# Norm roots by tile, new engine orders and a reworked start in a six-layer windowed-attention kernel

### Which function is being tuned?

```python
def attn_layer(x, Wqkv, qs, ksc, Wo):
    q, k, v = jnp.split(x @ Wqkv, 3, -1)          # per head of 64
    q = l2norm(q) * qs
    k = l2norm(k) * ksc
    q = q * cos * scale + rotate_half(q) * sin * scale
    k = k * cos / scale + rotate_half(k) * sin / scale
    return local_attention(q, k, v) @ Wo          # window 32, looks one window back
def ffn_layer(x, g, bln, W1, b1, W2, b2):
    a, gate = jnp.split((layernorm(x) * g + bln) @ W1 + b1, 2, -1)
    return a * gelu(gate) @ W2 + b2
...
h1 = einsum('eth,efh->etf', layernorm(x), ctx)
x = x + tanh(g_xattn) * einsum('etf,efh->eth', gelu(h1) * h1, ctx)
y = layernorm(x)
for i in range(6):
    y = attn_layer(shift_tokens(y), ...) + y
    y = ffn_layer(shift_tokens(y), ...) + y
x = x + tanh(g_ffn) * y
```

### Which lines change?

The q and k norms are clamped and rooted for each tile of 128 tokens (four chunks) instead of for both tiles at once. The order of the calls in every engine's `step` is new, and one value chunk changes places with a rotated one in `CHUNKS`. At the start, the loads of `ident`, the gates and the context stand in another order, two products go ahead of the wait for the tanh, five matmuls of zeros run on TensorE, waits ahead of the first step move into the first uses, `PW` is zeroed first, `QS` has memory of its own, and the rotary tables of layers 1 to 5 are made inside the steps, one layer ahead. ScalarE's table set for Ln and Exp is loaded ahead of the first step.

```diff
-CHUNKS = [..., (0, 4), (0, 5), (1, 4), (1, 5), (1, 1), (1, 2), (1, 3)]
+CHUNKS = [..., (0, 4), (0, 5), (1, 4), (1, 1), (1, 5), (1, 2), (1, 3)]
+WARM = 5
 # sync
-            for i in range(4):
+            sp.dma_start(X1[:, quarter(0), :], x_v[:, quarter(0), :]).then_inc(x_in[0], 16)
+            sp.dma_start(ident[:, :], c_ident).then_inc(ident_in, 16)
+            for i in range(1, 4):
                 sp.dma_start(X1[:, quarter(i), :], x_v[:, quarter(i), :]).then_inc(x_in[i], 16)
-            sp.dma_start(ident[:, :], c_ident).then_inc(ident_in, 16)
-            ... both gates
 # tensor
+            pe.wait_ge(warm_in, 1)
+            for _ in range(WARM):
+                mm(KB[0][:, :], T1[:, 0, 0:P], T1[:, 0, :], start=True, stop=True)
-            pe.wait_ge(const_in, 16 * 3)
-            pe.wait_ge(f_x1, NB)
-            pe.wait_ge(bf_done, 2)
             def step(n):
-                turn(n - 2, 7)
-                qkv(n - 1, 7)
-                sims(n - 2, 1, 1)
-                sims(n - 2, 1, 2)
-                sims(n - 2, 1, 3)
-                qkv(n - 1, 8)
-                qkv(n - 1, 9)
-                ffn_in_mm(n - 4, 0)
-                qkv(n - 1, 10)
-                ffn_in_mm(n - 4, 1)
-                attend(n - 3, 1, 0)
-                qkv(n - 1, 11)
-                attend(n - 3, 1, 1)
-                ffn_in_mm(n - 4, 2)
-                project(n - 3, 0)
-                qkv(n, 0)
-                project(n - 3, 1)
-                turn(n - 1, 0)
-                qkv(n, 1)
-                turn(n - 1, 1)
-                turn(n - 1, 2)
-                qkv(n, 2)
-                turn_xs(n - 3)
-                sims(n - 1, 0, 0)
-                turn(n - 1, 3)
-                qkv(n, 3)
-                turn(n - 1, 4)
-                sims(n - 1, 0, 1)
-                sims(n - 1, 0, 2)
-                sims(n - 1, 0, 3)
-                turn(n - 1, 5)
-                turn(n - 1, 6)
-                qkv(n, 4)
-                ffn_out_mm(n - 4)
-                turn_xn(n - 3)
-                attend(n - 2, 0, 0)
-                sims(n - 1, 1, 0)
-                attend(n - 2, 0, 1)
-                qkv(n, 5)
-                qkv(n, 6)
+                turn(n - 1, 2)
+                qkv(n, 0)
+                turn(n - 1, 3)
+                sims(n - 1, 0, 0)
+                project(n - 3, 1)
+                qkv(n, 1)
+                sims(n - 1, 0, 1)
+                sims(n - 1, 0, 2)
+                sims(n - 1, 0, 3)
+                qkv(n, 2)
+                turn(n - 1, 4)
+                turn(n - 1, 5)
+                turn_xs(n - 3)
+                qkv(n, 3)
+                turn(n - 1, 6)
+                ffn_out_mm(n - 4)
+                qkv(n, 4)
+                attend(n - 2, 0, 0)
+                sims(n - 1, 1, 0)
+                attend(n - 2, 0, 1)
+                sims(n - 1, 1, 1)
+                qkv(n, 5)
+                qkv(n, 6)
+                turn(n - 1, 7)
+                turn_xn(n - 3)
+                qkv(n, 7)
+                sims(n - 1, 1, 2)
+                sims(n - 1, 1, 3)
+                attend(n - 2, 1, 0)
+                qkv(n, 8)
+                qkv(n, 9)
+                ffn_in_mm(n - 3, 0)
+                ffn_in_mm(n - 3, 1)
+                attend(n - 2, 1, 1)
+                qkv(n, 10)
+                qkv(n, 11)
+                ffn_in_mm(n - 3, 2)
+                turn(n, 0)
+                turn(n, 1)
+                project(n - 2, 0)
 # in qkv
+                if n == 0 and i < 2:
+                    pe.wait_ge(f_x1, NB - 1 + i)
 # scalar
+            ... both gates' loads behind the first quarter of the context
+            act.preload_act_table_set("natural_log_exp_and_others")   # ahead of the steps
-            def roots(m):
+            def roots(m, t):          # roots(n - 1, 0) opens the step, roots(n - 1, 1) in its first half
-                act.wait_ge(ss_clamped, m + 1)
-                act.preload_act_table_set("natural_log_exp_and_others")
-                f(RC[:, :, :, :], RC[:, :, :, :], ACT.Ln).then_inc(norms, 1)
+                act.wait_ge(ss_clamped, 2 * m + t + 1)
+                if t == 1:
+                    act.preload_act_table_set("natural_log_exp_and_others")
+                f(RC[:, t, :, :], RC[:, t, :, :], ACT.Ln).then_inc(norms, 1)
                 ...
 # vector: conditioning
+            quarter_stats(0)
+            quarter_stats(1)
+            quarter_in(0)
+            quarter_stats(2)
+            quarter_in(1)
+            quarter_stats(3)
+            product(0)
+            quarter_in(2)
+            product(1)
+            quarter_in(3)
             dve.wait_ge(tanh_done, 1)
-            for b in range(NB + 3):
+            for b in range(2, NB + 3):
 # vector: step
-                inverse_sums(n - 2, 1)     # first
-                gated(n - 4, 0)
-                gated(n - 4, 1)
+                inverse_sums(n - 1, 1)     # at the end
+                gated(n - 3, 0)
+                gated(n - 3, 1)
+                turned(n - 1, 0)
                 ...
 # gpsimd
-            for l in range(1, DEPTH):
-                tables(l)
             def step(n):
-                scale(n - 1, 3)
                 scale(n - 1, 4)
                 scale(n - 1, 5)
                 ...
+                clamp(n, 0)                # after add(n, 3)
                 ...
-                clamp(n)
+                clamp(n, 1)                # after add(n, 5)
                 add(n, 6)
+                if n % NB == 2 and n // NB + 1 < DEPTH:
+                    tables(n // NB + 1)
-            def clamp(n):
+            def clamp(n, t):
-                pool.wait_ge(sq_summed, 8 * n + 8)
-                ts(RC[:, :, :, :], SSQ[:, :, :, :], 1e-24, None, ALU.max).then_inc(ss_clamped, 1)
+                pool.wait_ge(sq_summed, 8 * n + 4 * t + 4)
+                ts(RC[:, t, :, :], SSQ[:, t, :, :], 1e-24, None, ALU.max).then_inc(ss_clamped, 1)
```

More of the change, by code:

```diff
@@ L32 @@
 QK_SCALE = 8.0
-CHUNKS = [(0, 0), (0, 1), (0, 2), (0, 3), (1, 0), (0, 4), (0, 5), (1, 4), (1, 5), (1, 1), (1, 2), (1, 3)]
+CHUNKS = [(0, 0), (0, 1), (0, 2), (0, 3), (1, 0), (0, 4), (0, 5), (1, 4), (1, 1), (1, 5), (1, 2), (1, 3)]
 ROPES = [c for c in CHUNKS if c[1] < 4]
@@ L72, in flamingo_kernel @@
         mask = sb("mask", [P, TILES, 2 * WIN])
+        QS = sb("QS", [P, DEPTH, 2 * DH])
         cosc = sb("cosc", [P, TILES * 2 * DH])
@@ L116, in flamingo_kernel @@
         Y = V[:, 2, :, :].rearrange("p t n -> p (t n)").rearrange("p (k d) -> p k d", d=D)
-        QS = QT[:, 0:3, :].rearrange("p a n -> p (a n)").rearrange("p (l n) -> p l n", l=DEPTH)
         XCT = [OTS[:, 2 * i:2 * i + 2, :].rearrange("p a n -> p (a n)") for i in range(2)]
@@ L143, in flamingo_kernel @@
         tab_done = sem("tab_done")
+        warm_in = sem("warm_in")
         f_stats = sem("f_stats")
@@ L252, in _ @@
         def _(sp):
-            for i in range(4):
+            sp.dma_start(X1[:, quarter(0), :], x_v[:, quarter(0), :]).then_inc(x_in[0], 16)
+            sp.dma_start(ident[:, :], c_ident).then_inc(ident_in, 16)
+            for i in range(1, 4):
                 sp.dma_start(X1[:, quarter(i), :], x_v[:, quarter(i), :]).then_inc(x_in[i], 16)
-            sp.dma_start(ident[:, :], c_ident).then_inc(ident_in, 16)
-            sp.dma_start(gates[:, 0:1], wide(g_xattn.rearrange("(a n) -> a n", a=1), 0, P)).then_inc(gates_in, 16)
-            sp.dma_start(gates[:, 1:2], wide(g_ffn.rearrange("(a n) -> a n", a=1), 0, P)).then_inc(gates_in, 16)
             sp.dma_start(QS[:, :, 0:DH], wide(q_scale.rearrange("(a l) d -> a l d", a=1), 0, P)).then_inc(scale_in, 16)
@@ L483, in sims @@
                     if m == 0 and t == 0:
+                        pe.wait_ge(bf_done, 2)
                         for a in range(2):
@@ L619, in _ @@
             f = act.activation
-            for i in range(4):
+            act.dma_start(CTX[:, quarter(0), :], ctx_v[:, quarter(0), :]).then_inc(ctx_in[0], 16)
+            act.dma_start(gates[:, 0:1], wide(g_xattn.rearrange("(a n) -> a n", a=1), 0, P)).then_inc(gates_in, 16)
+            act.dma_start(gates[:, 1:2], wide(g_ffn.rearrange("(a n) -> a n", a=1), 0, P)).then_inc(gates_in, 16)
+            for i in range(1, 4):
                 act.dma_start(CTX[:, quarter(i), :], ctx_v[:, quarter(i), :]).then_inc(ctx_in[i], 16)
@@ L655, in _ @@
             f(identb[:, :], ident[:, :], ACT.Copy).then_inc(bf_done, 1)
+            act.preload_act_table_set("natural_log_exp_and_others")
             def step(n):
-                square(n - 1, 5)
+                roots(n - 1, 0)
                 exps(n - 2, 1)
+                evac_v(n - 1, 3)
                 gelu(n - 4, 0)
+                gelu(n - 4, 1)
+                evac_o(n - 3, 1)
                 square(n - 1, 6)
-                gelu(n - 4, 1)
+                premask(n - 1, 0)
+                evac_turned(n - 1, 0)
                 square(n - 1, 7)
-                evac_o(n - 3, 1)
```

(79 more changed lines are left out.)

### Where does the old version spend its time?

One profiled execution on the slowest core, in us unless ns is written; L12 is line 12 of the kernel. 1 busy time (PEld: TensorE's weight loads), 2 busy tenths in 40 slices (PEclk: granted clock), 3 DMA queues, 4 the chain that ended last, 5 costly groups with the idle time before them and its releaser, 6 DMA issues.

```text
span 1490.8 us, 54535 instructions
## 1 busy us (share of the span) xinstructions
PE 1436.3 (96%) x23106; PEld 973.6 (65%) x23106; DVE 1358.4 (91%) x2280; ACT 1099.9 (74%) x1762; POOL 1154.6 (77%) x1158
## 2 busy tenths in 40 slices
PE   6779999999999999999999999999999999999986
PEld 5346666666666666666666666666666666666665
DVE  7689999999999999999999999999999999999963
ACT  4467777777777777777777777777777877777762
POOL 3867887788788778878878887887888788778850
PEclk9889999999999999999999999999999999999998
DMA  7011211121122112112211311211131121112112
GB/s 219 1 28 29 47 38 29 28 55 43 43 62 65 29 29 66 47 43 60 52 29 28 84 43 43 62 37 29 42 84 43 43 50 34 29 29 55 29 32 52
DMA packets 50602, 70.39 MB, mean 47 GB/s; under 512 B 9396, under 2 KB 24248, under 8 KB 50360
## 3 DMA queue, kind: packets, MB, share of 16 engines
q1 hardware_dynamic: 47816, 64.28, 18.7%
q10 hardware_dynamic: 2544, 2.62, 0.6%
HBM read 18.64 MB, written 1.05 MB: 13 GB/s over the span
## 4 chain that ended last, share of the span: by engine, by line
PE 91%; DVE 3%; POOL 2%; ACT 2%; issue 1%; DMA 1%; SPq 0%; POOLq 0%; DVEq 0%; ACTq 0%
PE KB L443 34%; PE TQ L474 12%; PE M L544 10%; PE TQ L528 10%; PE SP L496 10%; PE M L581 9%; PE M L594 4%; POOL T L1100 1%; PE M L565 1%; PE M L557 1%; DMA gates<-in_g_ffn 1%; ACT SQ L771 0%; PE SP L350 0%; DVE T L910 0%; DVE T L913 0%
## 5 line engine op out<-in xcount | busy, mean ns | idle before, releaser
L443 PE MATMUL KB<-Wqkv,YF 128*128 128x512 f32 x1152 | 594.0, 612 | 13.6 <-DVE T L913 12.1
L1089 POOL TENSOR_TENSOR T<-T 128x512 f32<-128x512 f32 x384 | 482.8, 1274 | 143.2 <-DVE T L913 143.0
L1100 POOL TENSOR_TENSOR T<-T,RN 128x512 f32<-128x512 f32 x384 | 390.6, 1044 | 18.4 <-ACT RN L702 18.3
L910 DVE TENSOR_TENSOR T<-KB,TA 128x512 f32<-128x512 f32 x384 | 261.1, 680 | 17.8 <-ACT SQ L771 13.6
L771 ACT ACTIVATE SQ<-KB 128x512 f32<-128x512 f32 x384 | 228.8, 596 | 52.2 <-PE KB L443 43.8
L913 DVE TENSOR_TENSOR T<-KB,TB 128x512 f32<-128x512 f32 x384 | 261.0, 680 | 0.0
L1075 POOL TENSOR_TENSOR PB<-PB,RS 128x1024 f32<-128x1024 f32 x96 | 182.7, 1903 | 88.4 <-DVE RS L966 88.4
L443 PEld LDWEIGHTS KB<-Wqkv,YF 128*128 128x128 f32 x1152 | 189.2, 191 | 91.2 <-issue 55.5
L924 DVE TENSOR_REDUCE SSQ<-SQ 128x8 f32<-128x512 f32 x384 | 244.1, 667 | 0.7 <-ACT SQ L771 0.7
L474 PEld LDWEIGHTS TQ<-ident,T 128*128 128x128 f32 x1536 | 179.4, 142 | 99.9 <-issue 76.3
L474 PE MATMUL TQ<-ident,T 128*128 128x128 f32 x1536 | 224.7, 279 | 5.3 <-POOL T L1100 3.8
(11 more groups left out here) (76 smaller groups left out, 1656.1 us busy)
## 6 DMA issues: line engine op xcount, KB each, us to landing
PW<-PT SPq DMA_DIRECT2D x336, 128.0 KB
Wqkv<-in_L_ffn_Wqkv SPq DMA_DIRECT2D x15, 512.0 KB, 4.4
Wo<-in_L_ffn_Wo SPq DMA_DIRECT2D x6, 512.0 KB, 5.1
PW<-PT SPq DMA_DIRECT2D x48, 64.0 KB
W<-in_L_ffn_W SPq DMA_DIRECT2D x6, 341.0 KB
Wqkv<-in_L_ffn_Wqkv ACTq DMA_DIRECT2D x3, 512.0 KB, 9.5
T<-in_ctx ACTq DMA_DIRECT2D x4, 256.0 KB, 6.9
X<-in_x SPq DMA_DIRECT2D x4, 256.0 KB, 6.2
```

The source lines that it names most:

```text
L443: mm(KB[i % 2][:, :], YF[:, n % NB, t * P:(t + 1) * P], Wqkv[:, layer(n) % 2, c * CH:(c + 1) * CH], start=True, stop=True).then_inc(chunk_ ...
L910: tt(T1[:, (8 * n + i) % T1S, :].rearrange("p (k d) -> p k d", k=HPC), raw.rearrange("p (k d) -> p k d", k=HPC), wide(TA[:, layer(n):layer ...
L1089: tt(v, v, T2[:, (8 * n + i) % T2S, :], ALU.add).then_inc(added, 1)
L1100: tt(v, v, wide(r.rearrange("p (h a) -> p h a", a=1), 2, DH), ALU.mult).then_inc(qk_ready, 1)
```

### What were the times without the change?

| what | value |
|---|---|
| median of three runs | 1487.21 us (1487.13 to 1491.44) |
| profiled execution, its own time | 1492.59 us |
| its span in the trace | 1490.8 us |
| granted TensorE clock, mean | 0.989 |
| TensorE busy | 1436.3 us (96%) |
| VectorE busy | 1358.4 us (91%) |
| GpSimd busy | 1154.6 us (77%) |
| ScalarE busy | 1099.9 us (74%) |

### Faster or slower?

Run time went down by 1.4%.

| what | before | after |
|---|---|---|
| median | 1489.30 us (4 runs, 1487.13 to 1491.44) | 1470.65 us (4 runs, 1468.57 to 1471.29) |
| ratio | | 0.9863, 95% interval 0.9845 to 0.9882 |
| profiled execution, its own time | 1492.59 us | 1468.57 us |
| its span | 1490.8 us | 1466.7 us |
| granted TensorE clock, mean | 0.989 | 0.996 |

The change makes the kernel 18.65 us faster by the medians. The two profiled executions are 24 us apart: before's is slower than its four runs, after's is the fastest of its four.

A forecast was written before the change was run, and what follows sets the result against it. The prediction took TensorE to bound the middle and latency the two ends; 1487.2 us less 5 (steps), 4 (start), 3 (fill) and 3 (drain) gave 1472 us, range 1458 to 1488.

The forecast's parts named there:

- Leaving the tiled stretches five times instead of six nets 0.1 us a step, 5 us in all: Middle steps on TensorE: fewer exits from small tiled products to larger work save 0.1 us a step, 5 us over 48.
- The start gives 4 us: Before the first qkv: earlier loads, products ahead of the tanh wait and the dropped common wait give about 4 us.
- The fill gives 3 us by earlier turns: Filling of the pipeline: roots by tile release first turns before the whole batch's sums are in, giving 3 us.
- The drain gives 3 us: Draining, 18.5 of 66 us idle: roots by tile and a shorter remainder after the last qkv give 3 us.
- The tables inside the steps fall on an engine with slack: Inside the steps: later layers' tables land on an engine with slack; no term in the sum.
- Roots by tile release the turns: Filling: roots by tile let the first turns start before the whole batch's sums are in; the fill's 3 us.
- VectorE without slack makes it slower: Each step: VectorE's new order waits beyond its slack, adding perhaps 0.5 us, about 1496 us; slower by over 0.3% had 0.12.

### Why was the prediction right in its total and wrong in its terms?

The forecast was 1472 us, 15 us faster, and the measured times were 1470.65 us and 18.65 us faster. The main cause of the gain is the new orders of the engines together with the norm roots by tile: alone, on the old conditioning, they took the kernel from 1491.47 to 1474.02 us (ratio 0.9893, 0.9872 to 0.9914). They work at the two ends of the pipeline: in the profiles of this pair the fill of the first three batch-layers fell from 80.0 to 69.5 us and the rest from the last batch-layer's first chunk from 93.9 to 88.0, while the 44 even steps between took 1275.9 and 1276.0. Step by step:

- "Leaving the tiled stretches five times instead of six nets 0.1 us a step, 5 us in all": this step failed. The usual even step takes 28.89 us before and 28.87 us after. The exits themselves came out near the estimate, 0.95 us a step where before they cost 1.03. But I counted exits to full-array work only, and not the changes among small products: the sims now stand in five groups instead of four, with four changes between sims and attend instead of two, and take 3.03 us a step instead of 2.96. The Trainium skill, "TensorEngine Tiling (Array Packing)", section "Key Properties", says that a change of tiling mode, not just of tile, drains TensorE. Sims use 64 x 32 weights and attend 64 x 64, so by that rule their alternation costs too, and the trace agrees in kind with the 0.07 us; no run changed this alternation alone. The even stretch gave 3.1 us in the profiled pair, by fewer late steps (before had steps of 29.71 and 30.49 us, after none above 29.2), but nothing with the new orders alone.
- "The start gives 4 us": right in kind, too small. The first qkv chunk starts 6.8 us earlier in the profiled pair (34.2 for 41.0 us), and 5 to 6 us earlier against three other runs with the old conditioning (39.2 to 39.9). Of that the five matmuls of zeros give 0.1 us: without them it starts at 34.3. With them the first transposes take 0.27 us instead of 0.42, but the conditioning then waits for the last constant until 18.8 us and for GpSimd's tables and root behind it until 21.7 us.
- "The fill gives 3 us by earlier turns": right in kind, too small. It gave 8.7 us. TensorE was idle 17.0 us in the fill before and 12.6 after. Before, the chain ran through the clamp of all eight chunks, which came behind a 1.90 us norm in GpSimd's order, through ScalarE's 1.28 us table load to the roots, the scale and the first turn (TensorE's waits for a scale: 2.0 us before, 0.2 after; for VectorE's rotation: 12.1 and 10.1). And with the gaps the clock fell to the 1.2 GHz level for about 7 and 10 us. I saw a clock of 0.84 in the fill and gave it no term. With the old orders and useless matmuls in those waits, the clock in the fill rose from 0.87 to 0.98 and the fill fell from 80.0 to 76.2 us; the change has 71.3. By that run 3.8 us came back with the clock, and the other 4.9 us go with the shorter waits; which of the moved calls shortened them no run isolates.
- "The drain gives 3 us": right in direction, and its size isn't settled. From the very last qkv chunk to the end before took 69.0 us and the change 63.9; two more runs with the old orders and the new start took 69.6 and 67.4. But the change without its zeros, the same there, took 69.5 us at a clock of 0.86, and the new orders alone 63.5 at 1.00. A part of this term is the clock that an execution happens to get.
- "The tables inside the steps fall on an engine with slack": false by itself. With the old orders GpSimd was 77% busy and yet without slack in the loop: with the new start and tables inside its steps that kernel took 1494.19 us (ratio 1.0021, 1.0007 to 1.0035), each table call costing 1.65 us (steps of 30.54 us for 28.89). With the tables ahead again the ratio was 0.9977 (0.9959 to 0.9994). With the new orders the steps behind the tables take at most 29.1 us.
- "Roots by tile release the turns": only together with the rest. Put alone into the old orders, with tile 0's scales ahead of the norm, they made the kernel 4.0% slower (1549.39 us, every even step 30.2 us or more). The two fill steps did fall, from 30.0 and 29.9 to 28.7 and 28.5 us. But in the even steps the chain then ran through three scales (3.01 us) and the norm ahead of tile 1's clamp, and behind it through the table load and the root.
- "VectorE without slack makes it slower" did not happen. VectorE was busy 27.57 us in a step of 29.14 us after, and TensorE had no gap there.

The sum came out near by luck: a term of 5 us for which the usual step shows 0.02 us, about 1 us over 44 steps, stood beside terms for the start and the fill that were too small by 2.8 and 5.7 us in the profiled pair. The parts of that pair (start 6.8, fill 8.7, even stretch 3.1, rest 5.5) add up to 24.1 us, while the medians differ by 18.65 us; runs of before in one batch reach from 1486.67 to 1494.27 us, so sizes of 1 to 3 us in single profiles are not firm.

What stays open: why old-order steps at 13, 29 and 34 are 0.9 to 1.3 us long in two of the runs, and what the new start gives on the new orders. The ratios to before are 0.9863 with it and 0.9893 without, which is some 4.5 us, but their intervals overlap; the profiled spans differ by 6.7 us (1466.7 against 1473.4).

### What carries over to other kernels?

When one engine is busy all through the even steps, look for the gain of a new order at the pipeline's ends: take fill and drain apart, and give the clock behind each wait a term of its own. Count every change of tile shape in a step, and not only the exits to full-array work. Busy share says nothing of slack on an in-order engine; before putting 1.7 us of side work into it, look whether the chain ever passes through the place, since here 77% busy had none. A finer split of a dependency can lengthen the chain behind its second half, as it did here in the old orders (4.0% slower), so the calls around it are to be placed with it.

### What did the runs show of the hardware?

- TensorE's clock fell although no gap in the fill was longer than 3.2 us: with gaps of 2.7 and 1.2 us, the clock falling at the start of the second, it was granted 0.52 for 7 us; with gaps of 2.3 and 3.2 us, falling within the second, 0.51 for 10 us.
- The same sims (64 x 32 weights) in five groups with four changes to or from attend (64 x 64), instead of four groups with two, take 0.07 us more per step; going to full-array work costs 0.15 us before transposes, 0.16 before a feed-forward product and 0.19 before a qkv chunk or project.
- ScalarE's load of the table set for Ln and Exp takes 1.28 us, and it stood on the chain between clamp and root.
